# A second expert layer whose tokens are grouped by pair of experts, 60 blocks of 256 in two half-steps

## The edit

The second call of `ffn` becomes a function of its own, `ffn_pairs`. Tokens are grouped by their pair of experts (28 pairs, 60 blocks of 256 tokens), and a block goes through its two experts one after the other, in 120 half-steps. A gathered row holds the residual, the normalised token and both gates (258 floats; attention and the routing write them to `token_rows`); VectorE adds each half's product, times its gate, to the residual, and the finished rows are scattered to the output itself, so `picked`, its reload and the closing sum are gone. The bias b2 enters as one more product per half-step, from three float16 parts that GpSimd splits off while the first expert layer is set up. Places that no token holds repeat a token of their own block, so the second scatter of a block waits for its first. In the first layer, VectorE's `x_lo` moves behind the second `h_split`, and the code of the second layer leaves `ffn`.

```diff
+        self.b2_parts = sb("b2_parts", [3, NX, P], F16)
+        self.ones3 = sb("ones3", [3, P], F16)
...
+        sp.dma_start(b2_rest[:, :], A["b2"].rearrange("(o e) d -> o (e d)", o=1)).then_inc(b2_in, 16)
...
+        pool.wait_ge(b2_in, 32)
+        pool.tensor_scalar(b2_rest[:, :], b2_rest[:, :], 2.0 ** HSPLIT, None, ALU.mult).then_inc(split, 1)
+        for k in range(3):
+            pool.wait_ge(split, 1 + 2 * k)
+            pool.tensor_copy(b2_part[k][:, :], b2_rest[:, :]).then_inc(split, 1)
+            pool.wait_ge(split, 2 + 2 * k)
+            pool.tensor_tensor(b2_rest[:, :], b2_rest[:, :], b2_part[k][:, :], ALU.subtract).then_inc(split, 1)
+        for k in range(3):
+            pool.dma_start(X.b2_parts[k:k + 1, :, :].rearrange("o e d -> o (e d)"), b2_part[k][:, :]).then_inc(b2_kept, 16)
+        pool.wait_ge(b2_kept, 16 * 3)
...
-                if within(i, p, 2):
-                    x_lo(*on_by(i, p, 2))
                 if p == AHEAD - 2 and within(i, 0, AHEAD):
                     load_experts(dve, regs, 1 - half, i + 1)
                 h_split(i, p, 1)
+                if within(i, p, 2):
+                    x_lo(*on_by(i, p, 2))
                 if not (isinstance(j, int) and j < 1):
                     ii, pp = back_by(i, p, 1)
                     rows(ii, pp, expert(dve, regs, half if p >= 1 else 1 - half, pp))
...
+NP2 = NX * (NX - 1) // 2
+NBP = 60
+NHS = 2 * NBP
+NAP = BR * NBP
+RW = 2 * E + 2
+FIRST_OF = [a * (2 * NX - 1 - a) // 2 for a in range(1, NX - 1)]
+SB = 7
+FULL = B * T // BS
+SPARE = NBP - FULL
...
+        xs = [sb(f"xs{p}", [P, BR, RW]) for p in range(AHEAD)]
...
+        gatet = A["rows"][:, 2 * E:2 * E + 2].rearrange("(t p) k -> p t k", p=P)
...
+            sp.wait_ge(route, R["g_hi"])
+            sp.dma_start(gatet, gates[:, :, :]).then_inc(gates_kept, 16)
+            for k in range(AHEAD):
+                sp.wait_ge(scattered[k], 16 * BR * (NBP // AHEAD))
+            sp.wait_ge(gates_kept, 16)
...
+            def fetch(j):
+                for r in range(BR):
+                    pool.indirect_dma_start(xs[j % AHEAD][:, r, :], None, A["rows"], bass.IndirectOffsetOnAxis(
+                        ap=tokeni[:, BR * j + r:BR * j + r + 1], axis=0)).then_inc(fetched[j % AHEAD], 16)
+            def put(j, r):
+                if r:
+                    pool.wait_ge(scattered[j % AHEAD], 16 * (BR * (j // AHEAD) + r))
+                pool.indirect_dma_start(outt, bass.IndirectOffsetOnAxis(ap=tokeni[:, BR * j + r:BR * j + r + 1], axis=0),
+                                        ys[j % AHEAD][:, r, :], None).then_inc(scattered[j % AHEAD], 16)
+            for p in range(2):
+                pool.wait_ge(xn_kept[p], 16 * (NG // 2))
+            pool.wait_ge(gates_kept, 16)
+            pool.wait_ge(route, R["token"])
+            for j in range(AHEAD):
+                fetch(j)
+            for j in range(NBP):
+                pool.wait_ge(y_read, 2 * j + 2)
+                put(j, 0)
+                if j + AHEAD < NBP:
+                    fetch(j + AHEAD)
+                put(j, 1)
...
+            pairs(pe, NT // TQ, find)
...
+            def turn(i, p, half, oct):
+                j, b = block_of(i, p), p // 2
+                pe.wait_ge(fetched[2 * half + b], 16 * BR * (oct + 1))
+                if not early(j):
+                    pe.wait_ge(x_low, j - 1)
+                for r in range(BR):
+                    ins = nc.tensor.transpose(ps_x[b][:, P * r:P * r + P], xs[2 * half + b][:, r, E:2 * E], ident[:, :])
+                ins.then_inc(xT_ps, 1)
+            def up(i, p, e):
+                s, j, b, k = AHEAD * i + p, block_of(i, p), p // 2, p % 2
+                if k == 0:
+                    pe.wait_ge(x_low, j + 1)
+                if not early(s):
+                    pe.wait_ge(h_relu, FC * (s - 1))
+                for c in range(FC):
+                    o = ps_h[k][c // 2][:, BS * (c % 2):BS * (c % 2) + BS]
+                    for n, (w, x) in enumerate(((0, xh), (0, xl), (1, xh))):
+                        ins = nc.tensor.matmul(o, X.w1[w][:, bass.ds(e, 1), c, :].rearrange("p o d -> p (o d)"), x[b][:, :],
+                                               start=(n == 0), stop=(n == 2))
+                    ins.then_inc(h_ps, 1)
+            def down(i, p, e):
+                s, k = AHEAD * i + p, p % 2
+                if not early(s):
+                    pe.wait_ge(y_read, s - 1)
+                nc.tensor.matmul(ps_y[k][:, 0:BS].rearrange("p (r d) -> p r d", r=BR), X.ones3[0:3, :],
+                                 X.b2_parts[0:3, bass.ds(e, 1), :].to_broadcast([3, BR, P]), start=True, stop=False)
+                for r in range(BR):
+                    o = ps_y[k][:, P * r:P * r + P]
+                    for c in range(FC):
+                        if r == 0 and c % 2 == 0:
+                            pe.wait_ge(h_low, 2 * s + c // 2 + 1)
+                        for n, (w, h) in enumerate(((0, hh), (0, hl), (1, hh))):
+                            ins = nc.tensor.matmul(o, h[k][:, c, P * r:P * r + P],
+                                                   X.w2[w][:, bass.ds(e, 1), c, :].rearrange("p o d -> p (o d)"),
+                                                   start=False, stop=(r == BR - 1 and c == FC - 1 and n == 2))
+                ins.then_inc(y_ps, 1)
+            load_experts(pe, regs, 0, 0)
+            turn(0, 0, 0, 0)
+            def step(i, p, half, oct):
+                up(i, p, expert(pe, regs, half, p))
+                if p == AHEAD - 2 and within(i, 0, AHEAD):
+                    load_experts(pe, regs, 1 - half, i + 1)
+                if p % 2 == 0 and within(i, p, 2):
+                    turn(*on_by(i, p, half, oct, 2))
+                if not (isinstance(i, int) and AHEAD * i + p < 1):
+                    ii, pp, other, _ = back_by(i, p, half, oct, 1)
+                    down(ii, pp, expert(pe, regs, other, pp))
+            quads(pe, step)
+            down(NHS // AHEAD - 1, AHEAD - 1, expert(pe, regs, 1, AHEAD - 1))
...
+            did("filled", v.tensor_tensor(filled[:, :].rearrange("p (j r) -> p j r", r=BR), empty[:, :].rearrange("p (j r) -> p j r", r=BR),
+                                          first_row[:, :].unsqueeze(2).to_broadcast([P, NBP, BR]), ALU.mult))
+            did("token0", v.tensor_tensor(token[:, :], tid[:, :], filled[:, :], ALU.add))
+            did("token", v.tensor_copy(tokeni[:, :], token[:, :]))
...
+            def x_lo(i, p):
+                j, b = block_of(i, p), p // 2
+                dve.wait_ge(x_high, j + 1)
+                v.tensor_tensor(xl[b][:, :], bank[b][:, 0:BS], xh[b][:, :], ALU.subtract).then_inc(x_low, 1)
+            def h_split(i, p, c):
+                s, k = AHEAD * i + p, p % 2
+                if c == 0:
+                    dve.wait_ge(h_relu, FC * s + 2)
+                    if not early(s):
+                        dve.wait_ge(y_ps, s - 1)
+                    v.tensor_copy(hh[k][:, 0:2, :], h32[k][:, 0:2, :]).then_inc(h_high0, 1)
+                    dve.wait_ge(h_high0, s + 1)
+                else:
+                    dve.wait_ge(h_high1, s + 1)
+                v.tensor_tensor(hl[k][:, 2 * c:2 * c + 2, :], h32[k][:, 2 * c:2 * c + 2, :], hh[k][:, 2 * c:2 * c + 2, :],
+                                ALU.subtract).then_inc(h_low, 1)
+            def rows(i, p, half, oct):
+                s, k = AHEAD * i + p, p % 2
+                n = 2 * half + p // 2
+                dve.wait_ge(y_ps, s + 1)
+                if k == 1:
+                    dve.wait_ge(y_read, s)
+                    if not (isinstance(s, int) and s < 2 * AHEAD):
+                        dve.wait_ge(scattered[n], 16 * BR * oct)
+                for r in range(BR):
+                    x = xs[n][:, r, :]
+                    ins = v.scalar_tensor_tensor(ys[n][:, r, :] if k else half_out[:, r, :], bank[6 + k][:, P * r:P * r + P],
+                                                 x[:, 2 * E + k:2 * E + k + 1], half_out[:, r, :] if k else x[:, 0:E],
+                                                 ALU.mult, ALU.add)
+                ins.then_inc(y_read, 1)
+            x_lo(0, 0)
+            def step(i, p, half, oct):
+                if p % 2 == 1 and within(i, p, 1):
+                    x_lo(*on_by(i, p, half, oct, 1)[0:2])
+                h_split(i, p, 0)
+                h_split(i, p, 1)
+                if not (isinstance(i, int) and AHEAD * i + p < 1):
+                    rows(*back_by(i, p, half, oct, 1))
+            quads(dve, step)
+            rows(NHS // AHEAD - 1, AHEAD - 1, 1, NHS // AHEAD // 2 - 1)
...
-            ffn(nc, ctx, A, experts, ident, bank, "ffn1", A["x1"], None, True, raw)
-        attention(nc, ctx, A, heads, experts, ident, bank, A["x1"], A["x2"], A["x3"])
-        ffn(nc, ctx, A, experts, ident, bank, "ffn2", A["x3"], A["out"], False)
+            ffn(nc, ctx, A, experts, ident, bank, "ffn1", A["x1"], raw)
```

(82 more changed lines are left out.)

379 lines of the change are left out of this document (added).

## What the kernel has to compute

```python
def _L0_ffn_ref(x, Wg, W1, b1, W2, b2):          # 8 experts, 512 hidden features, the best 2 per token
    xs = x.reshape(-1, x.shape[-1])              # 8192 x 128
    gate_logits = xs @ Wg
    weights, sel = jax.lax.top_k(gate_logits, TOP_K)
    weights = jax.nn.softmax(weights.astype(jnp.float32), axis=1).astype(x.dtype)
    h = jax.nn.relu(jnp.einsum('td,edf->etf', xs, W1) + b1[:, None, :])
    out_e = jnp.einsum('etf,efd->etd', h, W2) + b2[:, None, :]
    picked = out_e[sel, tok[:, None]]
    return jnp.einsum('tk,tkd->td', weights, picked)
...
x = x + _L0_attn_a_ref(_layernorm(x), ...)
x = x + _L0_ffn_ref(_layernorm(x), ...)
x = x + _L0_attn_b_ref(_layernorm(x), ...)
x = x + _L0_ffn_ref(_layernorm(x), ...)
```

## Baseline

| quantity | value |
|---|---|
| median of 3 runs | 2486.9 us (2486.7 to 2493.09) |
| the profiled execution: its time, its span | 2493.8 us, 2492.0 us |
| granted TensorE clock, mean | 0.811 |
| busy: VectorE, TensorE, ScalarE, GpSimd | 77%, 70%, 58%, 56% |

### One profiled run, no edit

The page is one execution under the profiler, slowest core; times in us unless marked ns, Lnnn a source line. Parts: engine busy times, 40 slices in busy tenths (PEclk is TensorE's granted clock), DMA queues, the critical chain, the costliest instruction groups (busy, mean ns, idle before and its releaser), DMA issues. The chain is left out here.

```text
span 2492.0 us, 52022 instructions
## 1 busy us (share of the span) xinstructions
PE 1745.4 (70%) x16780; PEld 1396.7 (56%) x16780; DVE 1909.0 (77%) x4980; ACT 1433.7 (58%) x3721; POOL 1385.7 (56%) x1511
## 2 busy tenths in 40 slices
PE   4676767676654599965888888888855566776770
PEld 2454545454553388853777777777745245555560
DVE  7999999999978677765999999999947934344446
ACT  5676767676532377752777777777852334343440
POOL 3555555555500255532888888888740066666661
PEclk8687868787755599985999999999975578778785
DMA  1000000000240033331111222211122011111117
GB/s 27 13 13 26 13 26 13 26 14 25 86 127 22 22 81 79 79 58 34 51 53 53 54 54 53 53 49 53 42 80 70 2 44 43 44 43 43 43 43 211
DMA packets 186789, 122.58 MB, mean 49 GB/s; under 512 B 23936, under 2 KB 175392, under 8 KB 186528
## 3 DMA queue, kind: packets, MB, share of 16 engines
q1 hardware_dynamic: 151328, 74.13, 10.8%
q0 software_dynamic: 17920, 36.74, 6.1%
q10 hardware_dynamic: 17280, 8.40, 1.2%
HBM read 66.22 MB, written 44.04 MB: 44 GB/s over the span
## 5 line engine op out<-in xcount | busy, mean ns | idle before, releaser
L1054 POOL DMA_INDIRECT ffn_xs<-normed,ffn_tokeni x288 | 283.6, 985 | 446.5 <-DVE posi L1405 143.2
L1834 POOL TENSOR_TENSOR att_pl<-att_p,att_ph 128x384 f16<-128x384 f32 x512 | 462.9, 921 | 102.6 <-ACT att_ph L2054 93.8
L323 POOL TENSOR_TENSOR sq<-states,qS 128x256 f32<-128x256 f32 x256 | 250.6, 979 | 307.1 <-DVE states L733 306.1
L1238 ACT ACTIVATE ffn_h<-bank,b_cols 128x256 f32<-128x256 f32 x576 | 229.6, 473 | 319.4 <-remote 186.8
L543 ACT ACTIVATE decayed<-states,alpha 128x64 f32<-128x64 f32 x1024 | 272.2, 336 | 177.7 <-DVE states L733 175.9
L379 PE MATMUL bank<-sq,ident 128*128 128x128 f32 x1024 | 249.8, 415 | 96.9 <-POOL sq L323 96.9
L2148 DVE TENSOR_REDUCE att_mx<-bank 128x3 f32<-128x384 f32 x512 | 276.5, 550 | 51.5 <-PE bank L1895 48.7
L2051 ACT ACTIVATE att_p<-bank 128x384 f32<-128x384 f32 x512 | 251.7, 492 | 101.4 <-PE bank L1928 75.0
L379 PEld LDWEIGHTS bank<-sq,ident 128*128 128x128 f32 x1024 | 219.8, 239 | 130.9 <-POOL sq L323 104.1
L1161 PE MATMUL bank<-w_h,ffn_hh 128*128 x1152 | 239.7, 235 | 56.2 <-DVE ffn_hl L1429 28.0
L1161 PE MATMUL bank<-w_h,ffn_hl 128*128 x1152 | 238.8, 234 | 23.0 <-issue 22.9
(11 more groups left out here) (333 smaller groups left out, 5219.3 us busy)
## 6 DMA issues: line engine op xcount, KB each, us to landing
slots<-ffn_ys SPq DMA_DIRECT2D x72, 128.0 KB
ffn_x_all<-x SPq DMA_DIRECT2D x16, 512.0 KB, 5.2
normed<-ffn_xn ACTq DMA_DIRECT2D x32, 256.0 KB, 2.3
att_qz<-att_qp SPq DMA_DIRECT2D x256, 32.0 KB
ffn_yg<-picked SPq DMA_DIRECT2D x32, 256.0 KB, 4.5
ffn_xs<-normed,ffn_tokeni POOLq DMA_INDIRECT x288
xin<-in_x SPq DMA_DIRECT2D x64, 64.0 KB, 2.0
xres<-in_x SPq DMA_DIRECT2D x64, 64.0 KB, 2.0
```

Of the source, the lines that this page charges most:

```text
L323: nc.gpsimd.tensor_tensor(sq[:, t, :].rearrange("p (h i j) -> p h i j", h=HL, i=D), states[:, t, :].rearrange("p (h i j) -> p h i j", h=HL ...
L1054: pool.indirect_dma_start(xs[j % AHEAD][:, r, :], None, A["normed"], bass.IndirectOffsetOnAxis(ap=tokeni[:, BR * j + r:BR * j + r + 1], ax ...
L1238: nc.scalar.activation(h32[b][:, c, :], bank[2 + 2 * b + c // 2][:, BS * (c % 2):BS * (c % 2) + BS], ACT.Relu, bias=X.b1[:, bass.ds(e, 1), c],
L1834: nc.gpsimd.tensor_tensor(pl[:, h % RP, :], p32[:, h % RP, :], ph[:, h % RP, :], ALU.subtract).then_inc(low_done, 1)
```

## Forecast, written ahead of the run

The prediction took the old second-layer block loop to be bound by GpSimd's indirect DMAs. Its terms, -15 - 41 - 8 + 12 - 3 = -55 us, gave 2432 us, between 2385 and 2520.

## On the chip

About level: a run takes 0.25% more time than it did.

The changed kernel takes 2496.2 us against 2490.7 us before (medians of 34 runs each); the ratio is 1.0025, 95% interval [1.0016, 1.0033], some 4 to 8 us slower. The forecast was 2432 us.

The account below looks back on a forecast made before the run.

Parts of the forecast that it names:

- is nearly the first layer's block: Second expert layer's new block loop: a half-step costs 3.5 to 3.6 us, so the loop about 425 us, some 15 us shorter.
- Bound by GpSimd's indirect DMAs: Second expert layer's old block loop: four DMAs a block, about 1 us each plus gaps; 72 blocks make about 440 us.
- The way to the other side: New second-layer loop: TensorE starved or its clock falling, half-steps 4.3 us, loop 516 us, kernel about 2523 us; slower 0.18.
- the closing sum: End of the kernel: the sum of 49 us goes, against perhaps 8 us for the last scatters: 41 us less.
- routing: Before the second layer's loop: half the one-hot products go, 28 us; wider tables and filling give about 20 back: 8 less.
- VectorE's earlier split of the hidden values in the first layer: First layer's block loop: the earlier h_split may give 3 us.
- The split of the bias: Ahead of the first layer's first statistics: GpSimd's seven passes over 1,024 elements of one partition and a DMA add 12 us.

## Looking back

### Why the prediction was wrong

The main cause: in the new block loop GpSimd issues four indirect DMAs in a row, and in and just behind such a run TensorE stands idle though the profile shows nothing that it waits for (it puts such time down to "issue"), 51 us of 410. The loop took 481.5 us instead of the forecast 425; that ate what the change gave elsewhere.

- **The failed step: a half-step (one expert for one block of 256 tokens) "is nearly the first layer's block", 3.5 to 3.6 us.** It took 4.0 us. The prediction counted DMAs ("two in each") and not how they follow each other: the first layer's loop issues pairs with 1.2 us between them, the new one runs of four. With the same four DMAs a block held to runs of two, by a memset behind every second one, the loop took 415.8 us, 3.5 us a half-step, and the kernel 0.9786 [0.977, 0.9802] of the kernel before; the forecast was 2432 of 2486.9 us, 0.978. That this run meets the forecast so closely is in part luck: 10.5 us of issue are left in it, and with the scatters taken off GpSimd a half-step took 3.3 us, as the first layer's block does. Grouping the first layer's gathers by four, nothing else, made its loop 295.9 us instead of 248.
- **What it was not.** Half the gathered bytes changed the loop by 9 us (458.4 to 449.8); gathers that nothing reads in place of the scatters left it at 461.5 us; without the scatters on GpSimd, the rows stored by SyncE in order of blocks (so not where the layer needs them), it was 392.4 us. These are single runs. Nor is it a busy GpSimd as such: in attention (1200 to 1800 us of the changed kernel) GpSimd is busy 522 of 600 us, 421 of them with element-wise work and 105 with 109 indirect gathers that stand one by one between it, and TensorE waits for issue 0.5 us.
- **"Bound by GpSimd's indirect DMAs" in the old loop** was half the truth. The rows of TensorE's waits there put 97 us of 370 down to issue; GpSimd issued up to ten DMAs in a row. The prediction read TensorE's idle time as waiting for GpSimd's data. No run broke up the old loop's DMAs, so this is read from its rows alone.
- **The way to the other side was named rightly**: TensorE starved, 4.3 us a half-step and 516 us were said, 4.0 and 481.5 measured (its price for the kernel, 2523 us, lay outside the prediction's own range). The other half of that sentence did not come: the granted clock rose from 0.80 in the old loop to 0.98 to 1.00, the upper of its two levels (2.4 GHz), with TensorE busy 86 of 100 us instead of 69.
- **The other terms came near**: the closing sum (-38.5 us for -41; at the end two scatters each wait 2.4 us for the one before to land), routing (-5.3 for -8: the scan over 28 pairs takes 3.9 us instead of 1.2), VectorE's earlier split of the hidden values in the first layer (-3.6 for -3: TensorE's wait for it in the first loop, 880 to 1095 us, fell from 14.9 to 0.2 us, so most of that came back elsewhere). The split of the bias (+13.6 for +12) met its forecast by luck: seven passes of 2.5 us were said, and they took 1.03 to 7.00 us each, 19.2 together.

The Trainium skill ("Perfetto Trace Analysis", section "DMA Optimizations") says that balancing DMAs over the issuing engines may help where descriptor generation is the bottleneck. The run with SyncE's stores agrees in direction, 458.4 to 392.4 us; but GpSimd was no bottleneck here, as it stood waiting for finished rows in 146 of the changed loop's 410 us, and the gain came from TensorE's stalls.

What stays open:

- How a run of indirect DMAs holds TensorE up. The profile's list of DMA queues has one of instructions whose packets follow the matmuls, 39 packets (0.64 MB) for 3,878 matmuls in the changed loop's 410 us and 39 for as many in the 330 us with SyncE's stores. They took a median of 1.07 and 1.06 us, so it is not that these transfers became slower; nothing shows what happens between them and TensorE.
- The idle time listed is not the whole cost. Between the same two windows lie 80 us: 51 are issue, 5 the wait for the split, and 22 a longer busy time of TensorE (344.6 against 322.2 us), whose ends are modelled.
- Whether the 23 us between runs of two (415.8) and no scatters on GpSimd (392.4) are still this or the memsets and waits.
- Which way so small a difference goes elsewhere. On the chip where the new loop took 458.4 us the changed kernel would take some 2464 us, an estimate: 2511.5 us with the first layer's gathers grouped, less the 48 us by which that loop grew. That is 0.5% under the kernel before, where the result has it 0.25% above.

### What to carry to other kernels

Before a loop is costed by a similar one in the same trace, compare how the indirect DMAs follow each other on GpSimd, not only how many there are. Where TensorE's idle time is put down to issue, look at GpSimd at the same microseconds; break runs of three or more, or give stores that need no scatter to another queue. Waits alone may not keep them apart, since late events let several pass at once: check the runs in the trace.

### What the runs showed of the hardware

- TensorE's idle time without a wait, as a share of the loop, went with the length of the runs of indirect DMAs on GpSimd (1.0 us each, 0.3 us apart): 26% with up to ten in a row (the old loop, 97 us of 370), 10 to 12% with four (51 of 410; 26.7 of 260 in the grouped first layer), 4.5% with threes and fours between single ones (16.7 of 370), 3% with two and some 0.9 us between the pairs (10.5 of 350), 0.2% with pairs of narrow gathers 1.2 us apart (0.5 of 215).
- GpSimd's operations on one partition: the same cast of 1,024 elements took 3.35 us begun while VectorE split the weights (a 9.60 us stretch) and 1.03 us behind that, and a multiplication by a constant 7.00 us in the same stretch; a subtraction later took 2.11 us.
